# Norms finished in the layer in front, the last expert rows placed by TensorE, and semaphores cleared in the next layer's program

**Trace summary.** The page is one execution under the profiler, slowest core; times in us unless marked ns, Lnnn a source line. Parts: engine busy times, 40 slices in busy tenths (PEclk is TensorE's granted clock), DMA queues, the critical chain, the costliest instruction groups (busy, mean ns, idle before and its releaser), DMA issues. The chain is left out here.

```text
span 1591.1 us, 22678 instructions
## 1 busy us (share of the span) xinstructions
PE 1407.1 (88%) x7896; PEld 1046.8 (66%) x7896; DVE 1142.9 (72%) x2026; ACT 877.6 (55%) x1238; POOL 494.9 (31%) x407
## 2 busy tenths in 40 slices
PE   2999589999999974999497996899999999999697
PEld 2788433333333334887386785788998998998586
DVE  6523589999999956522476694798888888887575
ACT  2522227777777754422432776576776767765332
POOL 1444120000000021544100112557567566565100
PEclk7999759999999995999699897899999999999899
DMA  8523211111111009432300112223223223231200
GB/s 294 163 51 51 56 29 18 27 29 29 27 27 29 8 1 336 92 50 43 109 1 21 33 31 72 94 80 100 87 94 113 82 98 100 80 112 42 80 1 27
DMA packets 83022, 112.05 MB, mean 70 GB/s; under 512 B 11904, under 2 KB 60800, under 8 KB 82912
## 3 DMA queue, kind: packets, MB, share of 16 engines
q1 hardware_dynamic: 73152, 96.05, 20.0%
q0 software_dynamic: 9376, 14.16, 5.0%
q10 hardware_dynamic: 384, 0.39, 0.1%
HBM read 89.99 MB, written 11.93 MB: 64 GB/s over the span
## 5 line engine op out<-in xcount | busy, mean ns | idle before, releaser
L955 DVE TENSOR_REDUCE attn_max_chunks<-attn_scores 128x1 f32<-128x512 f32 x488 | 306.1, 684 | 23.6 <-PE attn_scores L1206 23.4
L1117 ACT ACTIVATE attn_probs<-attn_scoresT 128x1024 f32<-128x1024 f32 x256 | 247.9, 1022 | 111.8 <-PE attn_scoresT L1222 111.2
L1206 PEld LDWEIGHTS attn_scores<-attn_k_picks,attn_q_group 64*128 64x128 f32 x488 | 84.6, 189 | 173.2 <-DVE attn_max_chunks L955 165.3
L1206 PE MATMUL attn_scores<-attn_k_picks,attn_q_group 64*128 64x512 f32 x488 | 186.1, 462 | 10.9 <-DVE attn_max_chunks L955 2.3
L1637 DVE SCALAR_TENSOR_TENSOR ssm_scan_x<-ssm_scan_proj,ssm_w_conv,ssm_scan_x 128x1023 f32<-128x1023 f32 (+2 forms) x96 | 123.0, 1282 | 49.7 <-ACT ssm_scan_x L1632 47.4
L1222 PE MATMUL attn_scoresT<-attn_q_group,attn_k_picks 64*128 64x512 f32 x512 | 151.6, 433 | 3.3 <-ACT attn_probs L1117 3.3
L1234 PE MATMUL attn_o<-attn_probs,attn_v_group 128*32 128x512 f32 x1024 | 137.9, 611 | 0.4 <-ACT attn_probs L1117 0.3
L62 PE MATMUL ssm_scan_proj<-ssm_xnT_hi,ssm_w_in_hi 128*128 128x512 f32 x256 | 111.8, 437 | 17.4 <-DVE ssm_scan_x L1637 15.3
L293 POOL DMA_INDIRECT moe_sums<-moe_xn,moe_token x46 | 77.8, 1691 | 129.2 <-DVE moe_xn L430 123.4
L481 ACT ACTIVATE moe_xnT<-moe_gate 128x512 f32<-128x512 f32 x46 | 27.5, 598 | 153.6 <-PE moe_gate L64 153.6
L1632 ACT ACTIVATE ssm_scan_x<-ssm_scan_proj,ssm_b_conv,ssm_w_conv 128x1024 f32<-128x1024 f32 x32 | 38.6, 1205 | 132.6 <-DVE ssm_scan_v L2243 123.4
(11 more groups left out here) (361 smaller groups left out, 3385.8 us busy)
## 6 DMA issues: line engine op xcount, KB each, us to landing
ssm_cum_all<-ssm_cums SPq DMA_DIRECT2D x32, 512.0 KB, 3.7
ssm_scan_exp_cum<-ssm_cums SPq DMA_DIRECT2D x32, 512.0 KB, 3.7
moe_w_gate_lo<-in_moe_w SPq DMA_DIRECT2D x16, 512.0 KB, 11.3
moe_w_up_lo<-in_moe_w SPq DMA_DIRECT2D x16, 512.0 KB, 11.2
moe_w_down<-in_moe_w SPq DMA_DIRECT2D x16, 512.0 KB, 11.4
ssm_w_in<-in_in_w SPq DMA_DIRECT2D x64, 128.0 KB, 2.4
ssm_scan_w_out<-in_out_w SPq DMA_DIRECT2D x7, 512.0 KB, 3.8
moe_sums<-main_residual SPq DMA_DIRECT2D x2, 1024.0 KB, 5.8
```

The source lines that it names most:

```text
L955: return nc.vector.tensor_reduce(rmaxc[:, half, place:place + 1], chunk_bank(g, n), AX_X, ALU.max).then_inc(reduced, 1)
L1117: nc.scalar.activation(probs[s % 2][:, 2 * pair:2 * pair + 2, :], st_ps[pair][:], ACT.Exp, scale=SCALE).then_inc(exp_done, 1)
L1206: nc.tensor.matmul(chunk_bank(g, n), qs[b][head_rows(j), t * P:(t + 1) * P], kz[b][head_rows(j), j % 2, c * BANK:(c + 1) * BANK], start=Tr ...
```

**Starting point.**

| what | value |
|---|---|
| median of 3 runs | 1593.34 us (1591.83 to 1593.34) |
| the profiled execution | 1594.42 us, span 1591.1 us |
| granted TensorE clock, mean | 0.936 |
| TensorE matmul busy | 1407.1 us (88%) |
| VectorE busy | 1142.9 us (72%) |
| ScalarE busy | 877.6 us (55%) |
| GpSimd busy | 494.9 us (31%) |

**Computes.**

```python
def _layernorm(x, axis=-1, eps=1e-05):
    m = jnp.mean(x, axis=axis, keepdims=True)
    v = jnp.var(x, axis=axis, keepdims=True)
    return (x - m) / jnp.sqrt(v + eps)
...
    # expert layer, for each of 8 experts, 2 chosen per token
    for e in range(E):
        h = jax.nn.silu(x @ w1[e]) * (x @ w3[e])
        out = out + h @ w2[e] * weights[:, e:e + 1]
...
    x = L0_attn_x
    x = x + 0.5 * _L0_ffn_ref(_layernorm(x), ...)    # experts
    x = x + _L0_attn_ref(_layernorm(x), ...)         # attention
    x = x + 0.5 * _L0_ffn_ref(_layernorm(x), ...)    # experts
    x = x + 0.5 * _L1_ffn_ref(_layernorm(x), ...)    # sparse ffn
    x = x + _L1_attn_ref(_layernorm(x), ...)         # state space: preparation and scan
    x = x + 0.5 * _L1_ffn_ref(_layernorm(x), ...)    # sparse ffn
    return x
```

**Change tried.**

1. Mean and variance, root and reciprocal of a layer's norm are computed at the end of the layer in front, in tiles that all layers share; the constant of the root is set once, and ScalarE runs a small root ahead of the wait. In attention the statistics of the first four tiles stand ahead of the last two additions.
2. In an expert layer the last two of the 23 items are no longer added in DRAM. The reload waits for 21 additions; VectorE builds two matrices of zeros and ones, TensorE multiplies them with the two weighted items, and VectorE adds the product to the reloaded tiles.
3. Semaphores of a layer are cleared by GpSimd at the start of the next layer's program; the block for it is gone.
4. In attention one memset moves from VectorE to GpSimd.

```diff
-            sync.wait_ge(summed, 16 * ITEMS)
+            sync.wait_ge(summed, 16 * BY_DMA)        # BY_DMA = ITEMS - 2
...
         @block.gpsimd
         def _(pool):
+            sp.clear_former(pool)
...
-            for i in range(ITEMS):
+            for i in range(BY_DMA):
                 add_rows(i)
...
+            def spread(n):
+                nc.vector.tensor_tensor(goes_to[n][:], row_of[:, n, :].unsqueeze(1).broadcast_to([P, TT, P]),
+                                        tile_of[:, n, :].unsqueeze(2).broadcast_to([P, TT, P]), ALU.mult
+                                        ).then_inc(q["spread_done"], 1)
+            def add_last(n):
+                dve.wait_ge(reloaded[n], 16)
+                dve.wait_ge(q["spread_mm"], n + 1)
+                tiles = xres[:, 2 * n:2 * n + 2, :]
+                nc.vector.tensor_tensor(tiles, turn_banks[n][:].rearrange("p (t d) -> p t d", t=2), tiles, ALU.add
+                                        ).then_inc(q["row_added"], 1)
...
+                if i == EXPERTS:
+                    places_of_last()
+                if i in (EXPERTS + 1, EXPERTS + 2):
+                    spread(i - EXPERTS - 1)
             weigh(ITEMS - 1)
             for n in range(TT // 2):
-                dve.wait_ge(reloaded[n], 16)
-                token_stats(nc, stats, xres, (2 * n, 2 * n + 1))
+                add_last(n)
+                if n:
+                    dve.wait_ge(q["row_added"], n)
+                    norm.stats(nc, xres, (2 * n - 2, 2 * n - 1))
+                if n == 2:
+                    norm.mean_var(nc, range(2))
+            dve.wait_ge(q["row_added"], TT // 2)
+            norm.stats(nc, xres, (TT - 2, TT - 1))
+            norm.mean_var(nc, range(2, TT))
+            norm.inverse(nc, 0, 0, TT)
...
+            norm.load_root(nc)                       # ScalarE, end of the layer
+            norm.deviation(nc, 0, TT)
...
             turn_h(ITEMS - 1)
+            pe.wait_ge(q["spread_done"], 2)
+            pe.wait_ge(q["y_done"], ITEMS - 1)
+            for t in range(2):
+                spread_rows(0, t)
             down(ITEMS - 1, e_before)
+            for t in range(2, TT):
+                spread_rows(0, t)
+            pe.wait_ge(q["y_done"], ITEMS)
+            for t in range(TT):
+                last = spread_rows(1, t)
+                if t % 2:
+                    last.then_inc(q["spread_mm"], 1)
...
             # attention, VectorE, at the end
+            dve.wait_ge(fin, 2)
+            norm.stats(nc, xres, range(4))
+            norm.mean_var(nc, range(4))
             for p in range(2, 4):
                 add_projected(p)
-            token_stats(nc, stats, xres, range(4))
-            for p in range(2, 4):
                 dve.wait_ge(fin, p + 1)
-                token_stats(nc, stats, xres, (2 * p, 2 * p + 1))
+                norm.stats(nc, xres, (2 * p, 2 * p + 1))
+            norm.mean_var(nc, range(4, TT))
+            norm.inverse(nc, 0, 0, TT)
...
             # sparse layer, VectorE, at the end
                 dve.wait_ge(added, LAST)
-                token_stats(nc, stats, xres, range(LAST))
+                norm.stats(nc, xres, range(LAST))
+                norm.mean_var(nc, range(LAST))
+                norm.inverse(nc, 0, 0, LAST)
```

More of the change, by code:

```diff
@@ L28, with __init__ @@
 class Space:
-    def __init__(self, nc, ctx, prefix):
-        self.nc, self.ctx, self.prefix, self.sems = nc, ctx, prefix, []
+    def __init__(self, nc, ctx, prefix, layers=None):
+        self.nc, self.ctx, self.prefix, self.layers = nc, ctx, prefix, layers
+        self.sems, self.held = [], ExitStack()
     def sb(self, name, shape, dt=F32):
@@ L40, in sem, with clear_former, leave @@
     def sem(self, name):
-        self.sems.append(self.ctx.enter_context(self.nc.semaphore(f"{self.prefix}_{name}")))
+        self.sems.append(self.held.enter_context(self.nc.semaphore(f"{self.prefix}_{name}")))
         return self.sems[-1]
[L44 to L55, removed]
+    def clear_former(self, pool):
+        for former in self.layers:
+            numbers = sorted(s.num for s in former.sems)
+            at = 0
+            for n in range(1, len(numbers) + 1):
+                if n == len(numbers) or numbers[n] != numbers[n - 1] + 1:
+                    pool.sem_clear(range(numbers[at], numbers[n - 1] + 1))
+                    at = n
+    def leave(self):
+        for former in self.layers:
+            former.held.close()
+        self.layers[:] = [self]
 def matmul3(nc, out, lhs, rhs, start, stop):
@@ L69, in f32, with __init__, made_by, stats @@
     return ap.bitcast(F32)
[L72 to L76, removed]
+class TokenNorm:
+    def __init__(self, sp):
+        self.parts = sp.sb("token_stats", [P, TT, 6])
+        self.mv = sp.sb("token_mean_var", [P, TT, 2])
+        self.std = sp.sb("token_std", [P, TT])
+        self.rstd = sp.sb("token_rstd", [P, TT])
+        self.eps = sp.sb("token_eps", [P, 1])
+        self.root_ready = sp.sb("root_ready", [P, 1])
+    def made_by(self, sp):
+        self.stats_done, self.mv_done = sp.sem("token_stats_done"), sp.sem("token_mv_done")
+        self.std_done = sp.sem("token_std_done")
+    def stats(self, nc, x, tiles):
+        for t in tiles:
+            nc.vector.bn_stats(self.parts[:, t, :], x[:, t, :]).then_inc(self.stats_done, 1)
+    def mean_var(self, nc, tiles):
+        for t in tiles:
+            nc.vector.wait_ge(self.stats_done, t + 1)
+            nc.vector.bn_aggr(self.mv[:, t, :], self.parts[:, t, :]).then_inc(self.mv_done, 1)
+    def load_root(self, nc):
+        nc.scalar.activation(self.root_ready[:], self.eps[:], ACT.Sqrt)
+    def deviation(self, nc, first, end):
+        nc.scalar.wait_ge(self.mv_done, end)
+        nc.scalar.activation(self.std[:, first:end], self.mv[:, first:end, 1], ACT.Sqrt, bias=self.eps[:]).then_inc(self.std_done, 1)
+    def inverse(self, nc, n, first, end):
+        nc.vector.wait_ge(self.std_done, n + 1)
+        nc.vector.reciprocal(self.rstd[:, first:end], self.std[:, first:end])
 class LayerNorm:
-    def __init__(self, sp, stats, banks, keep_f32=True, parts=None):
+    def __init__(self, sp, norm, banks, keep_f32=True, parts=None):
         self.banks = banks
[L85 to L89, removed]
+        self.norm = norm
         self.xn = sp.sb("xn", [P, TT, D])
@@ L102 @@
     PAIRS = TT // 2
-    def tiles(self, half):
-        return range(TT // 2 * half, TT // 2 * (half + 1))
     def vector(self, nc, x, before_low_parts=lambda: None):
         eng = nc.vector
-        eng.memset(self.eps[:], LN_EPS).then_inc(self.eps_done, 1)
         for t in range(TT):
[L111 to L119, removed]
+            eng.tensor_scalar(self.xn[:, t, :], x[:, t, :], self.norm.mv[:, t, 0:1], self.norm.rstd[:, t:t + 1],
+                              ALU.subtract, ALU.mult).then_inc(self.xn_done, 1)
         before_low_parts()
@@ L128, in scalar @@
         eng = nc.scalar
[L129 to L133, removed]
         before_copies()
@@ L172, with moe_layer @@
 SPLIT_AHEAD = 3
-def moe_layer(nc, xres, stats, ident, route, w_gate, w1, w3, w2, rows, sums, pool_dma, tag):
+BY_DMA = ITEMS - 2
+def moe_layer(nc, layers, xres, norm, ident, route, w_gate, w1, w3, w2, rows, sums, pool_dma, tag):
     with ExitStack() as ctx:
[L184 to L188, removed]
+        sp = Space(nc, ctx, tag, layers)
         xn = sp.sb("xn", [P, TT, D])
@@ L236, in moe_layer @@
         xT_lo = [later[:, (2 + b) * D:(3 + b) * D].rearrange("p (k n) -> p k n", k=KD) for b in range(2)]
+        sent = send[:].rearrange("p a c n -> p (a c n)")
+        goes_to = [part.rearrange("p (t n) -> p t n", t=TT) for part in (later[:, 4 * D:4 * D + S], sent[:, 0:S])]
+        at_row = sp.sb("at_row", [P, 2], U32)
+        at_tile = sp.sb("at_tile", [P, 2], U32)
+        row_of = sp.sb("row_of", [P, 2, P])
+        tile_of = sp.sb("tile_of", [P, 2, TT])
         gate_ps = [sp.ps(f"gate{b}", [P, BANK]) for b in range(2)]
@@ L254, in moe_layer @@
         reloaded = [sp.sem(f"reloaded{n}") for n in range(TT // 2)]
+        norm.made_by(sp)
         gathered, rows_stored, summed = pool_dma["gathered"], pool_dma["rows_stored"], pool_dma["summed"]
-        ctx.callback(sp.clear_sems)
+        ctx.callback(sp.leave)
         block = ctx.enter_context(nc.Block())
@@ L315, in then @@
                 dve.wait_ge(q["router"], step)
-            nc.vector.memset(eps[:], LN_EPS).then_inc(q["eps_done"], 1)
             for t in range(TT):
[L319 to L327, removed]
+                nc.vector.tensor_scalar(xn[:, t, :], xres[:, t, :], norm.mv[:, t, 0:1], norm.rstd[:, t:t + 1],
+                                        ALU.subtract, ALU.mult).then_inc(q["xn_done"], 1)
             places = route["places"][:, 0:EXPERTS]
@@ L430, in weigh, with places_of_last @@
                 nc.vector.tensor_scalar(y[b][:], out_ps[b][:, 0:D], slot_w[:, i:i + 1], None, ALU.mult).then_inc(q["y_done"], 1)
```

(75 more changed lines are left out.)

71 lines of the change are left out of this document (36 added, 35 removed).

**Forecast.** At the joints and expert-layer tails the kernel was taken as bound by a chain of small steps, TensorE idle. The terms summed to -12.3 us, less about 1 us for the expert loop: 1582 us, range 1575 to 1589.

**Outcome.** The edit hardly moved the run time (-0.46%).

The changed kernel took 1583.5 us (median of 7 runs, 1581.29 to 1593.23), the kernel before in the same comparison 1591.83 us (1590.81 to 1593.34): ratio 0.9954, 95% interval 0.9937 to 0.9971.

What follows compares the result with a forecast made beforehand.

Steps and rivals of the forecast that it cites:

- The main cause: Expert-layer tails: reload lands during the last items, sixteen products replace it; the sparse layer starts 3.3 us earlier.
- Attention's start: Joint from first expert layer to attention: attention waits for xn as well as for weights, so -4.5 us.
- End of attention: Attention to second expert layer: four tiles' statistics move ahead of last additions, table load and barrier leave path: -3.3 us.
- The preparation: State-space preparation: xn starts some 4 us earlier, but the first projection waits for a later weight: 0 us.
- xn of the first expert layer: Start of the first expert layer: claimed to gain 0.7 us.
- Second sparse layer: Start of the second sparse layer: its weights are issued later, costing 0.5 us.
- Barriers: Barriers at the scan and at the end of the kernel: claimed to give -1.0 us.
- The loops over the experts: Expert loops, where VectorE builds the placing matrices: claimed to cost about 1 us.

Runs made afterwards that it cites:

- second profile: The changed kernel with nothing altered, profiled again beside the experiments: 1582.31 us, ratio 0.9933 to the kernel before.

**Why the prediction came out.**

**The main cause, forecast and shown.** The gain comes mainly from the tails of the two expert layers. There the last rows went to DRAM, were added, and came back before the next layer could start. The forecast was that this round trip would leave the path, that sixteen products on TensorE (put at 7.6 us) would replace it, and that the next layer would start 3.3 us earlier. With the placing products alone put into the kernel before, the kernel took 1585.32 instead of 1592.75 us (-7.4); with all items added in DRAM again and all else of the change kept, 1591.33 instead of 1582.31 us (+9.0). From the last weighted item to the next layer's first load it took 13.15 and 13.34 us before and 10.27 and 10.26 us after. The size of this term was right, 3.1 us at the sparse layer, but two parts of it missed in opposite directions. Four expert products took 1.99 us, which makes 8.0 us for sixteen and not 7.6; in the trace the groups of four start 1.7 us apart, and the fourteen products behind the last expert product end 6.0 us after it, where 6.8 had been allowed. From there to the next layer's first load the additions, statistics, root and barrier took 4.3 us, where 3.2 had been allowed. That the two nearly cancel is luck. The tails alone are worth 6.0 to 6.9 us by the traces (2.9 and 3.1 us in the changed kernel, 3.4 and 3.5 us alone in the kernel before); the rest of the 7.4 and 9.0 us is not located.

**Attention's start, forecast -4.5 us: too large.** The step was that attention waits for xn as well as for its weights, so that the norm ahead of the joint would add 1.2 us to the tail's 3.3. The tail brought 2.9, and the norm made ahead of the joint nothing that is seen: from the layer's first load to its first rotary operation it took 9.33 us before and 9.96 and 9.21 after. xn did start 3.1 us sooner after the load, but its eight operations took 5.66 us instead of the 2.8 of before. In the old order GpSimd's memsets had ended (182.56 us) when xn began (183.02); now both start together. With the memsets held back until xn was made, the eight took 2.67 us and the rotary operation came after 7.55 us, 1.8 us sooner than before the change: the norm ahead does pay at this joint once the memsets are out of its way. In the total this was not seen (1582.67 against 1582.31 us). One of the eight lasted 1.97 us, just over the 1.86 of the first memset, and two more 1.1 us, just over the 1.09 of each of the other two. The Trainium skill, SBUF — State Buffer, section Who interferes with whom, says that tensor_scalar can enter a mode that takes the port pair which VectorE shares with GpSimd, and that whoever has the pair keeps it for the whole instruction. The trace agrees: one 1.97 us operation where 0.40 is usual. The overlap could have been read ahead of time, since the memset on GpSimd stood at the layer's start in the old timeline.

**End of attention, forecast -3.3 us: right.** The step was that statistics, the root's table load and a barrier would leave the path. From the last addition to xn it took 6.30 us before and 2.64 after (-3.7). How much of it arrives behind the router depends on TensorE's clock there: from the last addition to the router's capped logits it took 14.31 us before, and 10.71 and 13.15 us in the two profiles of the changed kernel. The router's products took 4.00 and 3.98 us at a granted clock of 0.89 and 0.91, and 6.84 us at 0.50 in the last of the three.

**The preparation, forecast 0 us: the step that failed outright.** The argument was that an xn 4 us earlier would be worth nothing, because the first projection needs a weight that arrives later. That much is right. What it missed is what an early xn does to TensorE: the transposes run, then TensorE idles 5.8 us where it had idled 0.7, and the first twelve projections run at the lower of its two clocks (granted clock 0.50 instead of 1.00, 1.2 instead of 2.4 GHz: 0.63 us each instead of 0.40). The first convolution came 15.6 us after the layer's first load instead of 13.0. With xn held back by empty work until 4.6 us after the load, it was 13.00 us again. The whole preparation took 2.2 and 3.4 us more in the two profiles, but not all of that is shown to come from the early xn: it took 1.3 us more than before with xn held back (98.74 against 97.43), and 2.8 us more (100.26) with only the placing products put into the kernel before, where the norm stood in its old place and the first convolution came after 13.16 us. And the kernel with xn held back was no faster in total (1582.48 us). The Trainium skill, TensorE: Matmul & The Clock Gate, section What's actually happening, says that the array is throttled by default and that activity releases it; by that rule, with which this trace agrees (0.50 behind the idle 5.8 us, 1.00 behind 0.7), finishing a small piece of work early and then waiting costs clock on what follows.

**The small terms.** xn of the first expert layer: forecast -0.7, measured -0.8 and -0.7 (12.67 to 11.88 and 11.97 us). Second sparse layer: its weights were forecast to be issued 0.5 us later, and were 0.3 later (9.52 to 9.81 us behind the scan's last sums). Barriers: 1.0 us was booked for those at the scan and at the end, and they are 0.9 us shorter (1.51 to 1.13 us from the last copy of the preparation to the scan's first instruction, 1.47 to 0.92 us from the last addition to the store of the result); the others are inside the joints above. With a block of its own for each clearing put back, the profile shows 0.36 to 0.70 us more at each of the eight joints, 4.2 us in all, and the kernel took 1587.77 instead of 1582.31 us; those two groups of runs overlap. The loops over the experts, booked at +1, showed from the first to the last weighted item 113.44 us before and 113.18 and 112.43 after in the first layer, 112.16 before and 113.15 and 112.58 after in the second: no clear cost.

**The sum.** A gain of 11.3 us was forecast; 8.3 us was measured, and 11.5 us when both kernels were measured again (1593.85 and 1582.31 us). Added up stage by stage as above, the two profiles of the changed kernel give 7 and 9 us. The main cause was forecast rightly; what is missing lies in attention's start (by its first rotary operation 2.2 and 1.5 us less than forecast in the two profiles) and in the preparation (2.6 us at the first convolution), in part made up by the end of attention and by the loops over the experts. The total of 1583.5 us is nearer to the 1582 us forecast than the gain is, because the kernel before also ran 1.5 us below the figure that the forecast started from: that is luck. No run took the early norms back alone, so their own share of the gain is not shown. With all items added in DRAM, where norms, clearing and memset were as changed, 2.5 us of gain was left (0.6 to 8.0 by the interval), no more than the clearing alone accounts for.

**What to carry to other kernels.**

Where a layer ends in a round trip through DRAM, look for the last few pieces that can be finished on the chip, and start the reload before them: taking the last two of 23 items out of it gave 7.4 us alone, most of the gain here. Making an input ready earlier than the other inputs of the same step can cost time: it may meet another engine's work on the same port (eight operations took 5.66 instead of 2.67 us), and it may split TensorE's work by an idle gap, with the lower clock behind it. A block that only clears semaphores cost 0.4 to 0.7 us at each joint, and every layer had one on its path.

**What the runs showed of the hardware.**

One kernel's runs differ by as much as the whole change brings (1581.29 to 1593.23 us for the changed kernel), and the traces say in part where. In the scan, the stretch from its first instruction to its last sums took 511.2 us in the profile of the kernel before and 512.3 and 507.0 us in the two of the changed kernel, the last two with the same instructions. Windows 1005 to 1020 us of the kernel before and then of the changed kernel, second profile (columns as the first line names them; PEclk is the granted clock, 1.00 for 2.4 GHz):

```profile
core 0: us, PE busy (x) PEld busy (x) DVE busy (x) ACT busy (x) POOL busy (x), PEclk, DMA share, GB/s
1005.00:1020.00 15.00, 13.20 (x75) 11.54 (x73) 10.70 (x13) 8.61 (x10) 9.45 (x7) 0.84 0.41 124
```

```profile
1005.00:1020.00 15.00, 12.20 (x80) 10.68 (x80) 12.77 (x17) 11.06 (x17) 10.62 (x8) 1.00 0.46 142
```

Where the clock fell in this stretch (0.84), two successive heads of the scan took 17.1 us each, from one head's weight cast to the next; in the second profile of the changed kernel, where it did not, 14.7 and 13.8. In the second profile the clock did not fall there, nor in those with the memsets held back, with xn held back, with blocks of their own or with the placing products alone; with all items in DRAM it fell again. The scan took 505.1 to 507.1 us in these and 511.6 us in the last. So 4.2 of the 12.2 us by which the second profile of the changed kernel is shorter than that of the kernel before stand in the scan, whose heads the change does not touch. There is one profile of the kernel before, so whether its other executions go both ways too is not shown; 24 timed runs of it spread from 1589.84 to 1603.6 us.

The first router's 32 small products, 128x8 each, took 6.83 us in one execution and 3.94 in another of the same kernel, behind the same sixteen transposes. Where they took 6.83 us, the second eight of these transposes had already taken 1.92 instead of 1.64 us. The granted clock does not explain it here: the profile gives 1.00 over the 6.83 us and 0.90 over the 3.94 us. In the second expert layer the same products took 3.98 us at 0.91 and 6.84 us at 0.50.
